# A one-core transformer block: the order of work in the front and at the end, and TensorE products by zeros in its idle stretches

**Profiler page.** One profiled execution on the slowest core, in us unless ns is written; L12 is line 12 of the kernel. 1 busy time (PEld: TensorE's weight loads), 2 busy tenths in 40 slices (PEclk: granted clock), 3 DMA queues, 4 the chain that ended last, 5 costly groups with the idle time before them and its releaser, 6 DMA issues.

```text
span 620.6 us, 19710 instructions
## 1 busy us (share of the span) xinstructions
PE 497.4 (80%) x6151; PEld 461.3 (74%) x6151; DVE 352.7 (57%) x1254; ACT 377.6 (61%) x1118; POOL 288.1 (46%) x316
## 2 busy tenths in 40 slices
PE   3998987999716036989989998999999998999700
PEld 3985777988616023989989997999898988999600
DVE  3445567999788993556465765422235553332166
ACT  5471316777483473675887776756666567786503
POOL 4000000000015415776777774477777777777432
PEclk9997997999955556999999998999999999999955
DMA  7936000000240023665556674566598865777272
GB/s 223 268 92 279 3 4 3 0 0 0 69 203 2 1 84 107 189 185 159 171 168 190 180 244 142 154 193 195 167 276 275 251 212 173 199 219 235 94 270 68
DMA packets 55744, 92.25 MB, mean 149 GB/s; under 512 B 10352, under 2 KB 27120, under 8 KB 55152
## 3 DMA queue, kind: packets, MB, share of 16 engines
q1 hardware_dynamic: 45424, 72.35, 38.2%
q0 software_dynamic: 10240, 18.89, 9.9%
HBM read 78.07 MB, written 17.37 MB: 154 GB/s over the span
## 4 chain that ended last, share of the span: by engine, by line
PE 40%; DVE 20%; issue 14%; POOL 9%; ACT 8%; DMA 4%; DVEq 3%; SPq 0%; POOLq 0%; ACTq 0%
PE bank L2082 11%; PE bank L2075 10%; POOL yd L592 7%; DVE shared L1187 3%; DVE shared L1179 3%; PE bank L1680 2%; DMA shared<-yd 2%; DVE early L1444 2%; PE bank L1698 2%; DMA yd<-early 2%; PE bank L1708 2%; POOL shared L584 2%; PE bank L2025 2%; DVE early L1629 1%; DVEq L1629 1%
## 5 line engine op out<-in xcount | busy, mean ns | idle before, releaser
L908 ACT ACTIVATE value<-bank,shared 128x128 f32<-128x128 f32 x632 | 180.2, 369 | 97.4 <-PE bank L2075 92.3
L2082 PE MATMUL bank<-shared,value 128*128 x1264 | 172.1, 279 | 10.5 <-ACT value L908 5.5
L2075 PE MATMUL bank<-early,shared 128*128 x1264 | 171.7, 279 | 5.5 <-ACT early L916 3.4
L2082 PEld LDWEIGHTS bank<-shared,value 128*128 128x128 f32 x1264 | 154.3, 192 | 18.1 <-issue 16.8
L2075 PEld LDWEIGHTS bank<-early,shared 128*128 128x128 f32 x1264 | 154.6, 192 | 8.9 <-issue 8.4
L592 POOL DMA_INDIRECT yd<-early x128 | 127.8, 998 | 56.9 <-DVE early L1629 28.3
L584 POOL DMA_INDIRECT shared<-xd,early x128 | 125.1, 977 | 54.0 <-issue 48.1
L1629 DVE SCALAR_TENSOR_TENSOR early<-bank,value,early 128x128 f32 x158 | 55.4, 350 | 136.9 <-PE bank L2082 111.4
L555 POOL TENSOR_TENSOR shared<-shared,xn 128x512 f32<-128x512 f32 x4 | 5.1, 1269 | 182.3 <-DVE xn L1262 174.3
L1941 PE MATMUL bank<-ksp,shared 128*128 128x32 bf16 x1536 | 41.1, 178 | 0.0
L1941 PEld LDWEIGHTS bank<-ksp,shared 128*128 128x128 bf16 x1536 | 40.2, 97 | 0.1
(11 more groups left out here) (312 smaller groups left out, 700.5 us busy)
## 6 DMA issues: line engine op xcount, KB each, us to landing
shared<-w1b SPq DMA_DIRECT2D x158, 258.0 KB
w1b<-in_w_t SPq DMA_DIRECT2D x1, 4096.0 KB, 17.2
shared<-col_dram SPq DMA_DIRECT2D x1, 4096.0 KB, 12.9
shared<-in_w_t SPq DMA_DIRECT2D x1, 4096.0 KB, 12.4
att<-yd SPq DMA_DIRECT2D x8, 512.0 KB, 4.6
xd<-xnT SPq DMA_DIRECT2D x2, 1280.0 KB
shared<-xd,early POOLq DMA_INDIRECT x128, 3.7
yd<-early POOLq DMA_INDIRECT x128
```

The costliest lines, as they stand in the source:

```text
L908: ins = act.activation(hT[:, i % 2, tok(c)], bank[2 + i % 2][:, tok(c)], ACT.Gelu, bias=w1_now[:, i % WR, F + c:F + c + 1])
L2075: ins = mm(bank[2 + i % 2][:, tok(c)], w1_now[:, i % WR, tok(c)], x_now, start=True, stop=True)
L2082: ins = mm(bank[6 + i % 2][:, 0:D], hT[:, i % 2, tok(c)], w2_sb[:, bass.ds(e, 1), c, :] .rearrange("p a d -> p (a d)"), start=(c == 0), st ...
```

**Timings so far.**

- median of three runs: 622.58 us
- the profiled execution: time / span: 622.63 us / 620.6 us
- TensorE busy / VectorE busy: 497.4 us (80%) / 352.7 us (57%)
- ScalarE busy / GpSimd busy: 377.6 us (61%) / 288.1 us (46%)
- granted TensorE clock, 48 to 56 us: 0.69
- granted TensorE clock, 170 to 186 us / 186 to 200 us: 0.52 / 0.50
- granted TensorE clock, 580 to 585 us / 590 to 621 us: 1.00 / 0.50

**Reference program.**

```
x = x + LN(attention(LN(x)))      # Nystrom attention of batch 0, 32 landmarks, 8 heads, a convolution over v,
                                  # a pseudo-inverse by 6 iterations; 16384 graph edges weigh "value = LN(x) @ wv_w + wv_b"
x = x + LN(experts(LN(x)))        # 16 experts of 512 hidden units, 4 of 16 per row, their outputs weighted and summed
```

**Patch.**

1. Front. The product by `wv_sb` lags the transposes by two batches instead of one; the bands leave the batch loop. The last two value products, the bands and all of `v` come behind the landmark products in TensorE's order. VectorE takes the transposes' copies of odd batches, ScalarE those of even ones.
2. End. The second half's sums go by batch (4 tiles). VectorE adds batches 0 and 2; TensorE adds batches 1 and 3 in PSUM, by products with the identity; GpSimd adds none. Statistics, normalisation and the addition to x also go by batch, where the kernel before took one square root and one shift for 16 tiles.
3. TensorE multiplies zeros (bf16, 512 columns) at five places: 3 and 6 times beside the softmax over the graph's sums, 10 times ahead of the second layer's first transposes, 34 and 8 times ahead of the last sums.

```diff
-        YCUTS = [0, 2, 4, 8, TS]
-        YPOOL = 4
+        YCUTS = [b * NT for b in range(BH + 1)]
+        Y_PE = (1, 3)
...
+        def last_sum(t):
+            c = t // NT - BH
+            if c not in Y_PE:
+                return xn[:, t, :]
+            return bank[3 if t >= T - NT // 2 else Y_PE.index(c)][:, tok(t % NT)]
...
@@ GpSimd
-            for c in range(len(YCUTS) - 1):
-                t0, t1 = of_pool(c)
...
-                pool.wait_ge(*yk_at(1, c))
-                for k in range(TOPK):
-                    ins = pool.tensor_tensor(out=xn[:, TS + t0:TS + t1, :], in0=xn[:, TS + t0:TS + t1, :],
...
@@ ScalarE
-                if b >= 1:
+                if b % 2 == 1:
                     xnT_copy(b - 1)
-                if b >= 5:
-                    band_copy(b - 5)
-            xnT_copy(B - 1)
...
+            for c in range(len(BAND_CUTS)):
+                band_copy(c)
             for g in range(G2):
+                v_copy(2 * g)
+                v_copy(2 * g + 1)
                 act.wait_ge(s3_max, g + 1)
...
+            def last_std(c):
+                act.wait_ge(stat_ready, B + 6 + c)
+                act.activation(std[:, (BH + c) * NT:(BH + c + 1) * NT], mv[:, (BH + c) * NT:(BH + c + 1) * NT, 1],
+                               ACT.Sqrt, bias=eps_c[:, 0:1]).then_inc(std_ready, 1)
+            def last_norms(c):
+                act.wait_ge(norm_ready, B + 4 + c)
+                for t in range((BH + c) * NT if c < BH - 1 else T - NT // 2, (BH + c + 1) * NT):
+                    ins = act.activation(xn[:, t, :], last_sum(t), ACT.Identity, bias=nmr[:, t:t + 1],
+                                         scale=rstd[:, t:t + 1])
+                ins.then_inc(value_sum, 1)
+            table(1, ACT.Sqrt)
+            for c in range(BH):
+                last_std(c)
+                last_norms(c)
@@ VectorE
+            def xnT_copy(b):
+                dve.wait_ge(xnT_ps, b + 1)
+                v.tensor_copy(xnT[:, b * N:(b + 1) * N], bank[1][:, :]).then_inc(xnT_odd, 1)
...
+            last_adds(0, 0, NT)
+            last_stats(0)
+            last_adds(2, 2 * NT, 3 * NT)
+            last_shift(0)
+            dve.wait_ge(val_ps, B + 1)
+            last_stats(1)
+            last_stats(2)
+            last_shift(1)
+            add_up(BH)
+            last_shift(2)
+            dve.wait_ge(val_ps, B + 3)
+            last_stats(3)
+            add_up(BH + 1)
+            last_shift(3)
+            dve.wait_ge(norm_ready, B + 4 + 3)
+            for t in range(T - NT, T - NT // 2):
+                ins = v.tensor_scalar(xn[:, t, :], last_sum(t), rstd[:, t:t + 1], nmr[:, t:t + 1], ALU.mult, ALU.add)
             step(ins)
-            for b in range(BH, B):
-                add_up(b)
+            add_up(BH + 2)
+            add_up(BH + 3)
@@ TensorE
+            def idle(n, at):
+                for _ in range(n):
+                    mm(bank[at][:, :], zeros[:, 0:P], zeros[:, :], start=True, stop=True)
...
@@ the loop over the batches
-                if b >= 1:
-                    value_product(b - 1)
-                if 4 <= b < 4 + len(BAND_CUTS):
-                    band_product(b - 4)
+                if b >= 2:
+                    value_product(b - 2)
...
-            v_product(0)
-            value_product(B - 1)
-            v_product(1)
+            pe.wait_ge(wqkv_in, 16)
             pe.wait_ge(xl_ready, 1)
             for c in range(HP):          # ql, then kl
...
-            v_product(2)
+            value_product(B - 2)
             pe.wait_ge(colT_need, 1)
...
-            v_product(3)
+            value_product(B - 1)
+            for c in range(2):
+                band_product(c)
             pe.wait_ge(r3_ready, 1)
...
-            pe.wait_ge(v_ready, NT)
-            conv(0)
+            band_product(2)
+            v_product(0)
             pe.wait_ge(max_ready, 2)
...
             ins.then_inc(max_ps, 1)
+            for t in range(1, NT):
+                v_product(t)
+            pe.wait_ge(v_ready, NT)
+            conv(0)
             conv(1)
...
+            idle(3, 7)
             pe.wait_ge(arow_ready, 1)
...
+            idle(6, 7)
             pe.wait_ge(arow_ready, 3)
...
+            pe.wait_ge(stat_ready, B + 1)
+            idle(10, 7)
             for b in range(BH):
                 x2_T(b)
...
+            def last_sums(c, t0, t1):
+                at = t0 % NT * P
+                some = bank[3 if t1 == TS else Y_PE.index(c)][:, at:at + (t1 - t0) * P]
+                mm(some, ident[:, :], xn[:, TS + t0:TS + t1, :].rearrange("p t d -> p (t d)"), start=True, stop=False)
+                pe.wait_ge(*yk_at(1, c))
+                for k in range(TOPK):
+                    ins = mm(some, ident[:, :], yk[:, k, t0 * D:t1 * D], start=False, stop=(k == TOPK - 1))
+                ins.then_inc(val_ps, 1)
+            idle(34, 2)
+            pe.wait_ge(*yk_at(1, 0))
+            idle(8, 2)
+            pe.wait_ge(gT_ready, 10)
+            last_sums(1, NT, 2 * NT)
+            last_sums(3, 3 * NT, 3 * NT + NT // 2)
+            last_sums(3, 3 * NT + NT // 2, TS)
```

More of the change, by code:

```diff
@@ L288, in sandwich_kernel @@
             "r_ps", "r1_ready", "r3_ready", "s3_ps", "s3_max", "p3_ready", "p3T_ps", "p3T_ready", "a3v_ps", "a3v_ready")]
-        s1_ps, p1_ready, p1T_ps, p1T_ready = [sem(s) for s in ("s1_ps", "p1_ready", "p1T_ps", "p1T_ready")]
+        xnT_odd, p1_ready, p1T_ps, p1T_ready = [sem(s) for s in ("xnT_odd", "p1_ready", "p1T_ps", "p1T_ready")]
         xT_ready = sem("xT_ready")
@@ L384, in stored @@
             return yd.rearrange("(k s p t) d -> s p k (t d)", k=TOPK, s=S, p=P)[h, :, :, :]
[L386 to L391, removed]
         def act_lane(t):
@@ L401, in of_pair, with xnT_of @@
             return r.rearrange("p (c o l) -> p c o l", o=2, l=L)[:, :, o, :]
+        def last_sum(t):
[3 more added lines that the diff above has]
+            return bank[3 if t >= T - NT // 2 else Y_PE.index(c)][:, tok(t % NT)]
+        def xnT_of(b):
+            return (xnT_odd if b % 2 else xnT_ready, b // 2 + 1)
         def hot_slot(t):
@@ L616, in _ @@
                 results(m)
-            for c in range(len(YCUTS) - 1):
-                t0, t1 = of_pool(c)
-                if t0 == t1:
-                    pool.sem_inc(pool_done, 1)
-                    continue
-                pool.wait_ge(*yk_at(1, c))
-                for k in range(TOPK):
-                    ins = pool.tensor_tensor(out=xn[:, TS + t0:TS + t1, :], in0=xn[:, TS + t0:TS + t1, :],
[L626 to L630, removed]
         @block.scalar
@@ L650, in band_copy @@
                 act.wait_ge(band_ps, c + 1)
-                act.activation(band[:, :, :].rearrange("p h m -> p (h m)")[:, c * N:c * N + w], bank[4 + c][:, 0:w],
+                act.activation(band[:, :, :].rearrange("p h m -> p (h m)")[:, c * N:c * N + w], bank[2 + c % 2][:, 0:w],
                                ACT.Copy).then_inc(band_ready, 1)
@@ L683, in v_copy @@
                 act.wait_ge(v_ps, t + 1)
-                act.activation(v_sb[:, t, :], bank[4 + t % 3][:, :], ACT.Copy).then_inc(v_ready, 1)
+                act.activation(v_sb[:, t, :], bank[3 - t % 2][:, :], ACT.Copy).then_inc(v_ready, 1)
             def conv_copy(c):
@@ L697, in p1T_copy @@
                 act.activation(p1T[:, g, :], bank[5 - g][:, :], ACT.Copy).then_inc(p1T_ready, 1)
-            for t in range(2):
-                v_copy(t)
             for c in range(2):
                 act.wait_ge(ql_ps, c + 1)
-                act.activation(qlT[:, 2 * c:2 * c + 2, :].rearrange("p c n -> p (c n)"), bank[c][:, :], ACT.Copy,
+                act.activation(qlT[:, 2 * c:2 * c + 2, :].rearrange("p c n -> p (c n)"), bank[4 + c][:, :], ACT.Copy,
                                scale=DH ** -0.5 / LW).then_inc(ql_ready, 1)
-            v_copy(2)
             act.wait_ge(colT_ps, 1)
-            act.activation(colT[:, :], bank[7][:, 0:P], ACT.Copy).then_inc(colT_ready, 1)
-            v_copy(3)
+            act.activation(colT[:, :], bank[1][:, 0:P], ACT.Copy).then_inc(colT_ready, 1)
             act.wait_ge(r_ps, 1)
             for o in range(2):
-                ins = act.activation(of_pair(r3, o), bank[2 + o][:, 0:HP * L].rearrange("p (c l) -> p c l", l=L), ACT.Copy)
+                ins = act.activation(of_pair(r3, o), bank[4 + o][:, 0:HP * L].rearrange("p (c l) -> p c l", l=L), ACT.Copy)
             ins.then_inc(r3_ready, 1)
@@ L986, in _, with stats_of @@
             ins.then_inc(xT_ready, 1)
-            for b in range(B):
+            def stats_of(b):
                 dve.wait_ge(x_in[loaded(b)], 16)
                 row_stats(x, batch(b), stat_ready)
-                if b >= 1:
[L992 to L995, removed]
+            def xnT_copy(b):
+                dve.wait_ge(xnT_ps, b + 1)
+                v.tensor_copy(xnT[:, b * N:(b + 1) * N], bank[1][:, :]).then_inc(xnT_odd, 1)
+            stats_of(0)
+            for b in range(1, 6):
```

(111 more changed lines are left out.)

**After the run.** The kernel now needs 1.5% less time.

The changed kernel takes 610.44 us in the median of four runs (609.94 to 612.29), the kernel before 622.19 us in four (619.06 to 622.92). The ratio is 0.9847, with a 95% interval of 0.9802 to 0.9891: faster by 1.5%. The profiled execution took 609.99 us, with a span of 608.1 us.

The account below looks back on a forecast made before the run. All three changed stretches were taken to lie on the chain that sets the end, with TensorE bounding the front; 4 us, 3 us and 4 us sum to 11 us, giving 611.5 us, between 606 and 618.

Parts of the forecast that it names:

- The front: Stretch up to the pseudo-inverse, bounded by TensorE: idle time and half-clock time go, 4 us in all.
- half-clock time at the products on `r3`: In the front, two products taking 3.78 us against twice 0.86 us at full clock: about 2 us go.
- waits that the moved work fills: In the front, idle time filled by products moved behind the landmark products: 2 us more, an estimate.
- The middle: Second layer's first transposes, at half clock before: the zeros bring full clock and 3 us go, with some doubt.
- VectorE's statistics become the limit and about 2.5 us go: At the second layer's first transposes: ten products by zeros bring full clock, leaving VectorE's statistics as limit; about 2.5 us go.
- The zeros beside the softmax: In the middle, the products beside the softmax give 1 us more.
- The end: Last sums: TensorE does the additions behind the last landing, VectorE's chain by batch ends at 613.5, so 4 us go.
- the 2 us that were said: At the end, VectorE starts about 2 us later than 593.56, because the first cut is larger.
- The way to the other side, 625 us: Zeros don't hold the clock, TensorE's last sums come 2 us late, the front waits for ScalarE's copies: 625 us.
- the forecast of 11 us: Whole kernel: sum of 4 us in the front, 3 us in the middle and 4 us at the end.

**Why the prediction was right in its sum and wrong in a term.**

The kernel became 1.5% faster for two causes that add up. At the end TensorE adds two of the second half's four batches and VectorE the other two, where VectorE had added 13 of the 16 tiles; VectorE's additions set the end there: from the experts' last product to the end of the span it took 35.15 us before and 30.88 us after, and 34.01 us with all four batches added by VectorE; with the end of the change alone the kernel took 0.9929 of the time before. In the front, work that isn't needed yet moved behind the landmark scores, on TensorE and on ScalarE, so that the exponent of the scores starts 1.5 us after their products instead of 4.9 us; with the front alone the kernel took 0.9938 of the time before. Together the two make 8.3 us (3.9 and 4.4 us of 620.67 us); the whole change made 9.5 us by its ratio, with an interval of 6.8 to 12.3 us. The products by zeros have no measurable share: without those at the end the end took 0.7 us longer, without those in the middle the stretch from the graph's sums to the experts' last product took 0.1 us longer, and the kernels took 608.94 and 610.54 us, against 610.44 us with all of them.

- The front was put at 4 us, half of it half-clock time at the products on `r3` and half waits that the moved work fills. Traces of the front differ by when TensorE comes to full speed in the batch loop, between 20.06 and 29.55 us. Put on the same moment (an estimate, at 0.30 us for each microsecond, the slope between two traces of the new order) the new front leads by 2.9 to 4.1 us at the graph stage's end, so the size held. The split was not so clean: with the clock held up by products by zeros in the old order, the products on `r3` took 1.88 us instead of 3.60 us or more and nothing came of it (18.23 us from the first landmark projection to the pseudo-inverse, with and without), since ScalarE's exponent of the scores stood behind its copies of `v`. By these traces the gain takes the order of both engines; no run changed one alone. The moved work also sets the new limit: the pseudo-inverse's start is ready at 50.87 us, and its first product comes at 54.85 us, behind `v` products and the convolution in TensorE's order; what it would bring to move them further back was not run. About 2.6 us of the 6.0 us that the two profiled executions show at the pseudo-inverse are a clock that rose 5.2 us earlier (24.33 instead of 29.55 us, at 0.50 us for each microsecond), and the clock's rise differed by as much and more between executions of one order (20.06 to 28.59 us).
- The middle was put at 3 us. This is the step that failed: "VectorE's statistics become the limit and about 2.5 us go". The statistics did become the limit of the square root, but they had been 0.85 us from it already (they ended at 197.97 us, the last copy of the transposes at 198.82 us), and the ten zeros ahead of the second layer's transposes brought 0.2 us to the logits (28.1 us from the softmax's products, 28.3 us without the zeros). The second half of the rows, which VectorE scales behind the first before its statistics start, had been left out of the sum, and so had GpSimd: two of VectorE's short operations ahead of the logits ended with GpSimd operations in both kernels, and from GpSimd's first operation there to the logits it took 8.18 us before and 7.96 us after. The zeros beside the softmax brought 0.8 us, as forecast (1 us was said), and both gains were given back as the experts began at half clock (2.07 us for their first eight instructions, 1.17 us without the zeros); why the clock is low there stays open.
- The end was put at 4 us and took 4.3 us less, with TensorE's additions as the larger part (3.1 us), as argued. The first addition starts 9.4 us behind the experts' last product instead of 8.1 us, 1.3 us later and not the 2 us that were said.
- The way to the other side, 625 us, had TensorE adding at half clock and ending 2 us late, and the front waiting for ScalarE's copies. It was priced too high: without any zeros at the end TensorE's sums end 1.4 us later, since the clock rises during them (6.59 instead of 3.85 us for the first batch, then 1.89 us for the last half batch, as with the zeros), and the end is only 0.7 us longer. In the front of the changed kernel TensorE waits 0.69 us for a copy of `v`.
- That the forecast of 11 us meets 11.75 us in the medians is in part luck. The middle lacks 3 us, and something else stood in for it: the two profiled traces differ by 2.9 us from the graph sums to the experts' last product (418.76 and 415.90 us), where kernels with the middle of before took 415.35 us, 415.91 us and 417.35 us. That part goes with the spread between executions and isn't shown to be the change's.

**What to carry to other kernels.**

Before a clock is warmed up for a stretch, add up the chain of every other engine to the same event: a stretch is shortened only down to the next chain, and here that was 0.2 us away at the logits and nothing beside the scores. Work that nothing needs yet should stand behind the products whose results the other engines are waiting for, on TensorE and on the engine that copies results out, both; here the first product of the pseudo-inverse still waited 4.0 us behind such work. And where a vector engine's additions set the end and TensorE idles, TensorE can take some of them in PSUM: here that was worth 3.1 us, and 2.4 us where its sums began at the low clock.

**What the runs showed of the hardware.**

TensorE came to full speed between 20.06 and 29.55 us in executions in which it was busy without a gap from 9.8 us on: near 20.1, 24.3 or 28.6 us with the new order of products, near 26.1 or 29.6 us with the old. With the new order each microsecond moved the first product of the pseudo-inverse by 0.5 us (52.72 us for a rise at 20.06 us, 56.95 us for one at 28.59 us), so traces with one and the same front differ by up to 4.2 us there. The granted clock of the profile reads 1.00 from 8 to 30 us in the two traces before and after; only the durations tell it (1.51 us and then 0.79 us for the same eight instructions that average the landmark rows).

VectorE's addition of two arrays in SBUF slowed beside GpSimd's at the end of the kernel before: 0.97 us for 768 columns in the first, 1.37 us in the three that ran wholly beside GpSimd's additions. The Trainium skill, in "SBUF — State Buffer", section "Who interferes with whom", says that a VectorE instruction with two inputs in SBUF contends with a GpSimd instruction that reads SBUF; the trace agrees, by the 0.40 us between the two. A VectorE operation of 16 columns ahead of the second layer's logits took 1.25 us where it began 0.04 us after a GpSimd operation of 1.26 us, and ended 0.03 us behind it; without the zeros in the middle the same operation fell between two GpSimd operations and took 0.17 us.
